# Storing the last 64 KB of a gated block as two DMAs from two engines' queues

## The diff under test

The store of `outT` is cut by partitions. SP stores partitions 0 to 63 and ScalarE, after its last cast, stores partitions 64 to 127. Both wait for the same semaphore of VectorE's last instruction; ScalarE's half counts on a semaphore of its own, and each engine waits for its own half to land before it ends.

```diff
         out_done = sem("out_done")
+        half_out_done = sem("half_out_done")
@@ sync_program
             sp.wait_ge(last_out_ready, 1)
-            sp.dma_start(out_turned, outT[:, :]).then_inc(out_done, 16)
+            sp.dma_start(out_turned[0:P // 2, :], outT[0:P // 2, :]).then_inc(out_done, 16)
             sp.wait_ge(out_done, 16 * len(DOWN_BLOCKS))
@@ scalar_program, after the loop over the pieces
+
+            act.wait_ge(last_out_ready, 1)
+            act.dma_start(out_turned[P // 2:P, :], outT[P // 2:P, :]).then_inc(half_out_done, 16)
+            act.wait_ge(half_out_done, 16)
```

## The program it belongs to

```python
def fake_quant(x, scale, zp):
    q = jnp.clip(jnp.round(x / scale + zp), 0.0, 255.0)
    return (q - zp) * scale

x = x + tanh(g_xattn[0]) * (fake_quant(layernorm(x)) @ fake_quant(ctx))   # per batch, 1024 x 1024
h = layernorm(x)
gate_out = h @ (gate_t * gate_s[:, None]).T        # 1024 -> 3584, int32 weights in {-1, 0, 1}
up_out   = h @ (up_t * up_s[:, None]).T
x = x + tanh(g_ffn[0]) * ((silu(gate_out) * up_out) @ (down_t * down_s[:, None]).T)
```

## Where the time went without the edit

| what | value |
|---|---|
| time, median of 3 runs | 155.94 us (155.9 to 156.07) |
| profiled execution, its own time | 155.87 us |
| span of its slowest core, core 4 | 154.5 us |
| spans of the 8 cores | 151.8 to 154.5 us |
| TensorE / VectorE / ScalarE busy | 62% / 58% / 51% of the span |
| DMA engines' time in SP's queue (q1) | 95.4% of 16 engines' span |
| HBM rate over the span | 319 GB/s |

### Its profile

The page is one execution under the profiler, slowest core; times in us unless marked ns, Lnnn a source line. Parts: engine busy times, 40 slices in busy tenths (PEclk is TensorE's granted clock), DMA queues, the critical chain, the costliest instruction groups (busy, mean ns, idle before and its releaser), DMA issues. The chain is left out here.

```text
span 154.5 us, 2025 instructions; the slowest of 8 cores (151.8 to 154.5 us)
## 1 busy us (share of the span) xinstructions
PE 95.1 (62%) x673; PEld 63.2 (41%) x673; DVE 89.9 (58%) x210; ACT 79.4 (51%) x118; POOL 5.3 (3%) x10
## 2 busy tenths in 40 slices
PE   0000289705599999986566565765576466767664
PEld 0000223204378888875345444653422122323243
DVE  0486599598937999856465365553853421442253
ACT  3057799506504888754553455544635432433443
POOL 1001204400000000000000000000000000000000
PEclk9999999975559999999999999999999999999999
DMA  3999999999999999999999999999999999999982
GB/s 114 247 274 325 334 329 344 335 350 346 348 329 344 325 308 342 335 333 363 335 337 339 335 348 342 339 316 331 337 348 348 348 335 348 327 330 321 317 300 82
DMA packets 8791, 49.38 MB, mean 320 GB/s; under 512 B 977, under 2 KB 1873, under 8 KB 3794
## 3 DMA queue, kind: packets, MB, share of 16 engines
q1 hardware_dynamic: 8786, 49.32, 95.4%
HBM read 48.80 MB, written 0.52 MB: 319 GB/s over the span
## 5 line engine op out<-in xcount | busy, mean ns | idle before, releaser
L295 PE MATMUL ps<-xT,w 128*128 128x256 f16 x448 | 54.2, 281 | 18.1 <-PEq L293 18.1
L342 ACT CAST w<-stage 128x1024 f16<-128x1024 int32 (+5 forms) x53 | 45.7, 866 | 35.9 <-DMA stage<-in_down 21.0
L470 DVE CAST w<-stage 128x1024 f16<-128x1024 int32 (+5 forms) x53 | 30.7, 581 | 45.7 <-DMA stage<-in_down 24.3
L295 PEld LDWEIGHTS ps<-xT,w 128*128 128x128 f16 x448 | 44.2, 101 | 28.0 <-issue 21.9
L317 PE MATMUL ps<-w,hid 128*128 128x512 f16 (+1 forms) x112 | 23.9, 354 | 12.4 <-DVE w L470 11.6
L317 PEld LDWEIGHTS ps<-w,hid 128*128 128x128 f16 x112 | 9.7, 98 | 26.5 <-DVE w L470 18.2
L397 ACT ACTIVATE silu<-gate,gs_eff 128x128 f32<-128x128 f32 x28 | 9.7, 394 | 17.6 <-DVE gate L481 17.6
L251 PE MATMUL ps<-ident,a_q 128*128 128x128 f16 x8 | 1.0, 308 | 17.8 <-ACT a_q L357 17.8
L481 DVE TENSOR_REDUCE up<-ps 128x256 f32<-128x512 f32 x14 | 9.6, 686 | 3.8 <-PE ps L295 3.2
L325 ACT ACTIVATE stage<-stage,x_row,der 128x1024 f32<-128x1024 f32 x8 | 9.5, 1231 | 4.1 <-DMA stage<-in_ctx 4.1
L262 PE MATMUL ps<-w,aT 128*128 128x512 f16 x32 | 9.9, 486 | 1.2 <-ACT aT L362 1.2
(11 more groups left out here) (69 smaller groups left out, 42.0 us busy)
## 6 DMA issues: line engine op xcount, KB each, us to landing
stage<-in_gate_up SPq DMA_DIRECT2D x28, 1024.0 KB, 20.8
stage<-in_down SPq DMA_DIRECT2D x7, 1024.0 KB, 24.6
stage<-in_ctx SPq DMA_DIRECT2D x4, 1024.0 KB, 13.3
stage<-in_down SPq DMA_DIRECT2D x5, 768.0 KB, 22.5
stage<-in_down SPq DMA_DIRECT2D x4, 384.0 KB, 17.0
stage<-in_down SPq DMA_DIRECT2D x4, 256.0 KB, 9.8
x_row<-in_x SPq DMA_DIRECT2D x1, 543.5 KB, 5.0
stage<-in_down SPq DMA_DIRECT2D x2, 192.0 KB, 9.8
```

Source lines behind the costliest of these rows:

```text
L295: mm = pe.matmul(ps[:, 2 * g + a, j * 2 * P:(j + 1) * 2 * P], weights[:, a, k, :], xT[:, k, :, :].rearrange("p m c -> p (m c)"), start=(k ...
L342: nc.scalar.copy(w16[:, ring_slot(p), mine], stage[:, (p + CTX_SLOTS) % STAGE, mine]).then_inc(act_cast, 1)
L470: V.tensor_copy(w16[:, ring_slot(p), mine], stage[:, (p + CTX_SLOTS) % STAGE, mine]).then_inc(dve_cast, 1)
```

## On the chip

Run time went up by 0.7%.

The changed kernel takes 157.25 us (157.09 to 157.71, 4 runs) against 156.0 us for the kernel before (155.9 to 156.23): a ratio of 1.007, 95% interval 1.0044 to 1.0096, so 0.7 to 1.5 us slower.

The account below looks back on a forecast made before the run. The prediction took one closing chain, last matmuls, outT, then SP's store and its landing, to bound the kernel. It summed 155.94 - 0.1 + 0.1 = 155.94 us and forecast 155.95 us, 155.6 to 156.5.

Parts of the forecast that it names:

- What bounds the end: End of slowest core: last matmuls 152.50, outT 152.87, store issued 152.90, landing about 154.43; ScalarE free 0.77 us before outT.
- The issue hardly depends on size: Last store's issue on SP: 4 KB took 347 ns, 64 KB 332 ns, so SP's half still costs 0.33 us.
- At best 0.1 us comes off: Last store, issue to landing, 1.5 us: mostly fixed, same 16 DMA engines; better overlap of halves saves at most 0.1 us.
- The cost of the second queue: End of the kernel: second issuer and a previously unused queue, the later of two landings counting; 0.1 us added.
- The rival, a late first transfer on ScalarE's queue: ScalarE's half-store: half of the 2.0 us excess of SP's first load gives 156.9 us; chance of slower overall 0.28.

## Looking back

### Why the prediction was wrong

The kernel was forecast at 155.95 us (155.6 to 156.5), no change; it took 157.25 us against 156.0 us. The loss has two parts: **the end of every core became 0.53 us longer, 0.42 us of it because a store of half the partitions is issued more slowly and lands later than one of all 128; and 0.3 to 0.4 us were added outside every core's span, which comes with the use of ScalarE's DMA queue.** The prediction sized the first wrongly and had no term for the second.

1. *What bounds the end.* Right: the store comes last, nothing ahead of it changed, and ScalarE was free 0.77 us before outT was ready, as forecast. The chain's last computing step is the same VectorE instruction before and after.

2. *The issue hardly depends on size, so SP's half still costs 0.33 us.* This step failed. It rested on 4 KB in 0.35 us and 64 KB in 0.33 us, but the first of these is a load of a single row, which took up to 0.70 us on the other cores, and the second has all 128 partitions. Half the partitions took 0.52 us on SP and 0.55 us on ScalarE, and the halves landed 1.8 and 2.0 us after issue where the whole took 1.5 us. From the end of outT to the end of the span went 1.61 us before and 2.14 us after, the mean of 8 cores. With both halves issued by SP alone a half still took 0.52 to 0.59 us to issue, so a second issuer is not needed for it; with the store cut by columns instead, 128 partitions in each half and both engines issuing at once, the issues were 0.33 and 0.37 us and the time from outT's end to the span's end 1.72 us. So 0.42 us (2.14 - 1.72) belong to the cut by partitions and 0.11 us to the rest of the change. On ScalarE the issue accounts for 0.18 us of the 0.42 us (0.55 against 0.37 us), and the rest lies between its end and the landing. What in the cut by partitions makes the issue longer, the count of 64 or something else in the half's shape, is not settled: no store of a third height was tried. The nearest rows are one-row 4 KB loads that ScalarE issued 25 to 39 us into the run; they took 0.47 to 0.51 us, so 64 partitions are not the only shape whose issue is dearer than that of 128.

3. *At best 0.1 us comes off if the halves overlap better.* Even that was not there. Cut by columns, which avoids the dear shape, the time from outT's end to the span's end was still 0.1 us longer than with one store (1.72 against 1.61 us). The 1.5 us are nearly all independent of the bytes: 32 KB of 128 partitions landed in 1.5 us as 64 KB did. The Trainium skill, in "DMA: Bandwidth & Descriptors", "Rules for kernel authors", advises against two transfers to disjoint partition halves, since both run on the same engines, and for one transfer of 128 partitions. The runs agree with the advice (2.14 against 1.61 us at the end of the cores); but most of that came with the halves' shape, as the 1.72 us of the cut by columns over the same two queues show.

4. *The cost of the second queue, put at 0.1 us without a reason.* Inside the span about that was found: with the whole store from ScalarE the time from outT's end to the span's end was 1.67 us, and with the cut by columns 1.72 us, against 1.61 us. Outside the span the prediction had no term, and this is the second step that failed. In the kernel before, an execution's time exceeded its slowest core's span by 1.48 and 1.52 us on average in two groups of 23 executions, and with both halves on SP, which has the second semaphore too, by 1.47 us. In all kernels that used ScalarE's queue it was more: 1.85 us in the change, 1.80 with the whole store on ScalarE, 1.84 with the cut by columns, and 1.69 and 1.67 us with nothing but a 4 KB load from ScalarE that no one needs. That last pair, 0.17 and 0.19 us above the kernel before of its own group, shows that the mere use of the queue widens this difference. It doesn't reach the change's 0.33 to 0.37 us: the larger values stand where the last store was the queue's first transfer, and when an early load was put ahead of that in the changed kernel that difference was 1.61 to 1.77 us. As those two ran in different groups, this is a hint and not shown. The times bear it out less sharply: the cut by columns cost 0.35% (0.07 to 0.63%) and the 4 KB load 0.16% (-0.06 to 0.38%). What the device does in that time is not in the trace.

5. *The rival, a late first transfer on ScalarE's queue, 156.9 us.* It had the right side and nearly the size, with a cause that the runs refute for the landing. The whole store as the first transfer of that queue landed in 1.6 us, and after an early load had used the queue the half still landed in 2.0 to 2.1 us. The 5.0 us of SP's first load, from which the price was taken, was no measure of a first small store.

The 0.53 us at the end of the cores and the 0.33 to 0.37 us outside the spans make about 0.9 us of about 1.1 us (0.7 to 1.5); the rest is within the interval.

### What to carry to other kernels

The small last store was mostly a fixed time here (1.5 us from SP for 32 or 64 KB of 128 partitions), so halving its bytes gained nothing; look at the issue and landing times of the exact shape instead, and don't take them from a transfer of another height. Ask of every change that brings a second DMA queue whether the program used that queue already: its price of 0.2 to 0.4 us was in no span and no chain, and only the difference between the execution's time and its span showed it. Compare the last few microseconds on all cores, which repeat within 0.2 us where the whole time scatters by more, and average that difference over many executions: in the kernel before it ran from 1.36 to 1.65 us, and the 1.37 us of the one traced execution would have made the price look larger.

### What was not expected of the hardware

- A store of 64 partitions of 512 B took SP 0.52 to 0.59 us to issue, one of 128 partitions of 512 B or of 256 B 0.33 us.
- ScalarE issued a store of 128 partitions in 0.37 us where SP took 0.33 us, and it landed 1.6 us after issue on all cores, where SP's took 1.5 to 1.6 us.
- One 4 KB load on a queue that was not used otherwise widened the mean difference between time and span from 1.52 to 1.69 us in one group of runs and from 1.48 to 1.67 us in another.
